# A cross-attention block's 64 units, written out as one pipeline across two layers

### What does this kernel compute?

```python
def _cross_attention(q_in, kv_in, wq, bq, wk, bk, wv, bv, wo, bo, bias_k, bias_v):
    qh = (q_in @ wq + bq).reshape(b, q_len, H, K)
    kh = (kv_in @ wk + bk).reshape(b, t, H, K)
    vh = (kv_in @ wv + bv).reshape(b, t, H, K)
    kh = jnp.concatenate([kh, jnp.broadcast_to(bias_k, (b, 1, H, K))], axis=1)
    vh = jnp.concatenate([vh, jnp.broadcast_to(bias_v, (b, 1, H, K))], axis=1)
    weights = jax.nn.softmax(jnp.einsum('bqhk,bthk->bhqt', qh, kh) / scale, axis=-1)
    return jnp.einsum('bhqt,bthk->bqhk', weights, vh).reshape(b, q_len, H * K) @ wo + bo
def _forward(x, xf_1, xf_2, ...):
    x = x + _cross_attention(_layer_norm(x, ...), xf_1, ...)   # layer 1
    x = x + _cross_attention(_layer_norm(x, ...), xf_2, ...)   # layer 2
    h = _layer_norm(x, ...)
    return x + jax.nn.gelu(h @ w_fc1 + b_fc1, approximate=False) @ w_fc2 + b_fc2
```

### What does the change do?

The loops over the layers and over the units are gone on all engines; each engine's program runs 65 slots, written out one after the other. The front of unit 32, the first of layer 2, is in the same slot as the back of unit 31, the last of layer 1 (before they were two slots). The normalization of the next layer's groups is now in slots 30, 31, 32 and 33. The rows of biases for a layer are set in slot 29. Offsets that came from loop registers are constants.

```diff
+            LAST = NL * UNITS
-            def turning(L, at, last):
-                if at == 0:
-                    return L, G - 1
-                if last and at > LASTP + 1:
-                    return L + 1, at - LASTP - 2
+            def norm_at(n):
+                k, at = n // UNITS, n % UNITS
+                if n <= 0:
+                    return 0, G - 1 + n
+                if at >= UNITS - 2:
+                    return k + 1, at - UNITS + 2
+                if k >= 1 and at <= 1:
+                    return k, at + 2
                 return None
-            def slots(e, L, slot):
-                slot(L, L * UNITS, 0, L * HP, None, False)
-                with e.Fori(0, UNITS // OLD - 1) as i:
-                    for u in range(OLD):
-                        slot(L, L * UNITS + i * OLD + u + 1, u + 1, L * HP + i * 2 + (u + 1) // G, i * 2 + u // G, False)
-                i = UNITS // OLD - 1
-                for u in range(OLD):
-                    slot(L, L * UNITS + i * OLD + u + 1, u + 1,
-                         L * HP + i * 2 + (u + 1) // G if u < OLD - 1 else None, i * 2 + u // G, True)
+            def bridged(n):
+                return n >= 1 and (n - 1) % UNITS >= UNITS - G
...
-                    with e.Fori(1, SETS // 2) as i:
-                        for a in range(2):
-                            m = i * 2
-                            e.wait_ge(w_split, m + a - 1)
-                            e.wait_ge(bw_done, m + a - 1)
-                            load(m + a, a)
+                    for m in range(2, SETS):
+                        e.wait_ge(w_split, m - 1)
+                        e.wait_ge(bw_done, m - 1)
+                        load(m, m % 2)
...
-                    with e.Fori(0, NL) as L:
+                    for L in range(NL):
                         norm_lo(e, norm, L, G - 1)
-                        split(L * HP + 1, 1)
-                        with e.Fori(0, HP // 2 - 1) as i:
-                            for a in range(2):
-                                split(L * HP + i * 2 + 2 + a, a)
-                        split(L * HP + HP, 0)
+                        for m in range(L * HP + 1, (L + 1) * HP + 1):
+                            split(m, m % 2)
                         for g in range(G - 1):
                             norm_lo(e, norm, L + 1, g)
...
-                    def slot(L, n, at, pair, hp, last):
+                    def slot(n):
+                        front, back, pair = n < LAST, n >= 1, n // G
+                        norm_now, norm_before, bridge = norm_at(n), norm_at(n - 1), bridged(n)
...
-                        if norm_now is not None and bridge and front:
-                            e.wait_ge(ptb_out, L * G + at - LASTP)
+                        if norm_now is not None and back and front:
+                            if bridge:
+                                e.wait_ge(ptb_out, Lb * G + gb + 1)
+                                e.wait_ge(bw_out, Lb + 1)
                             norm_turn(e, norm, *norm_now, PROJ[2:])
...
-                    with e.Fori(0, NL) as L:
-                        slots(e, L, slot)
+                    for n in range(LAST + 1):
+                        slot(n)
...
+                            if Lb + 1 < NL:
+                                bias_rows(Lb + 1)
...
+                    def bias_rows(L):
+                        e.memset(BWT[:, :, :], 0.0).then_inc(bwt_sum, 1)
+                        e.wait_ge(bwt_sum, L * BWTN + 1)
+                        e.tensor_copy(BWT[:, :, H + 1], PM[:, L * LNP + 4:L * LNP + 6]).then_inc(bwt_sum, 1)
...
-                    with e.Fori(0, NL) as L:
-                        e.memset(BWT[:, :, :], 0.0).then_inc(bwt_sum, 1)
-                        e.wait_ge(bwt_sum, L * BWTN + 1)
-                        e.tensor_copy(BWT[:, :, H + 1], PM[:, bass.ds(L * LNP + 4, 2)]).then_inc(bwt_sum, 1)
-                        slots(e, L, slot)
+                    bias_rows(0)
+                    for n in range(LAST + 1):
+                        slot(n)
```

More of the change, by code:

```diff
@@ L41 @@
 ROWS_M = C_B1 + 8
-OLD = 8
 def program(nc, x, ctx_in, mask, wall, vech, vecm, b_fc2, qw, kw, vw, ow, out_b, w1, w2, b2, out):
@@ L216, in program @@
             BWTN = HP + 2
-            LASTP = OLD - G
             vec_in = sem("vec_in")
@@ L297, in split @@
                                                 WHI[a][:, j, :, :].bitcast(F32), ALU.subtract)
-                        e.tensor_tensor(E2[a][:, :, :], EA[:, bass.ds(2 * m, 2), :], EB[:, bass.ds(2 * m, 2), :],
+                        e.tensor_tensor(E2[a][:, :, :], EA[:, 2 * m:2 * m + 2, :], EB[:, 2 * m:2 * m + 2, :],
                                         ALU.subtract)
-                        e.tensor_copy(PB[a][:, :, :], PH[:, :, bass.ds(2 * m, 2)]).then_inc(w_split, 1)
+                        e.tensor_copy(PB[a][:, :, :], PH[:, :, 2 * m:2 * m + 2]).then_inc(w_split, 1)
                     e.wait_ge(e_made, 3)
@@ L317, in _ @@
                 def _(e):
-                    def slot(L, n, at, pair, hp, last):
-                        g, a, ab = at % G, (at // G) % 2, ((at - 1) // G) % 2
-                        front, back = pair is not None, hp is not None
+                    def slot(n):
+                        g, a, ab = n % G, (n // G) % 2, ((n - 1) // G) % 2
+                        front, back, pair = n < LAST, n >= 1, n // G
+                        L, Lb, gb = n // UNITS, (n - 1) // UNITS, (n - 1) % G
                         toks = slice(g * GTOK, (g + 1) * GTOK)
-                        norm_now, bridge = turning(L, at, last), last and at > LASTP
+                        norm_now, norm_before, bridge = norm_at(n), norm_at(n - 1), bridged(n)
                         if front:
@@ L326, in slot @@
                                 e.wait_ge(w_split, pair + 1)
-                            if at < G:
-                                e.wait_ge(norm.lo, (L * G + at + 1) * DC)
+                            if n % UNITS < G:
+                                e.wait_ge(norm.lo, (L * G + g + 1) * DC)
                             for j, half, done, free in ((0, 1, q_done, v_out), (1, 0, k_done, k_out)):
[L331 to L339, removed]
+                                if j == 1 and norm_before is not None:
+                                    e.wait_ge(norm.scaled, (norm_before[0] * G + norm_before[1] + 1) * DC)
+                                if j == 1 and bridged(n - 1):
+                                    e.wait_ge(ptb_out, (n - 2) // UNITS * G + (n - 2) % G + 1)
+                                    e.wait_ge(bw_out, (n - 2) // UNITS + 1)
                                 for h in range(2):
@@ L367, in slot @@
                             else:
-                                e.wait_ge(norm.scaled, ((L + 1) * G + G - 2) * DC)
-                            gb = at - LASTP - 1
+                                e.wait_ge(norm.scaled, (norm_before[0] * G + norm_before[1] + 1) * DC)
                             for p in range(GT):
@@ L373, in slot @@
                             if gb == 0:
-                                e.wait_ge(bwt_sum, (L + 1) * BWTN)
+                                e.wait_ge(bwt_sum, (Lb + 1) * BWTN)
                                 for c in range(DC):
@@ L385, in slot @@
                                     i = e.matmul(bank[3 + h][:, p * P:(p + 1) * P],
-                                                 V[(at - 1) % 2][:, p, h * K:(h + 1) * K],
+                                                 V[(n - 1) % 2][:, p, h * K:(h + 1) * K],
                                                  PRT[:, h * GT + p, :], start=True, stop=True)
@@ L390, in slot @@
                             values(1)
-                        if at == 0:
+                        if n == 0:
                             e.wait_ge(k_out, 2 * n + 2)
@@ L423, in slot @@
                             if bridge:
-                                e.wait_ge(bw_out, L + 1)
-                                e.wait_ge(ptb_out, L * G + at - LASTP)
+                                e.wait_ge(bw_out, Lb + 1)
+                                e.wait_ge(ptb_out, Lb * G + gb + 1)
                             for j in range(2):
@@ L431, in slot @@
                                     if bridge:
-                                        e.matmul(dst, PTT[:, (at - LASTP - 1) % 2, ts], BW[:, :], start=True, stop=False)
+                                        e.matmul(dst, PTT[:, gb % 2, ts], BW[:, :], start=True, stop=False)
                                     for h in range(2):
@@ L465, in _, with slot @@
                     e.wait_ge(ctx_lo, G * DC)
-                    with e.Fori(0, NL) as L:
-                        slots(e, L, slot)
+                    for n in range(LAST + 1):
+                        slot(n)
                 @block.scalar
                 def _(e):
[L471 to L474, removed]
+                    def slot(n):
```

(30 more changed lines are left out.)

### What does the profiler show before the change?

How to read it: one execution, slowest core, us unless ns; L and a number is a source line. 1 busy time by engine, 2 the same in 40 slices (tenths; PEclk the granted TensorE clock), 3 DMA queues, 4 the chain that set the end, 5 groups by cost and what they waited for, 6 DMA issues and landing times. The chain is left out here.

```text
span 1511.0 us, 29462 instructions
## 1 busy us (share of the span) xinstructions
PE 1426.2 (94%) x11575; PEld 1274.8 (84%) x11575; DVE 895.5 (59%) x1929; ACT 626.1 (41%) x1053; POOL 340.7 (23%) x322
## 2 busy tenths in 40 slices
PE   4999999999999899999999999998898999997898
PEld 3899899899998778988998999986787888887787
DVE  6566567566666646666665666665523377776422
ACT  4533344334333543433343344343422336666521
POOL 4201101101011111101101011020754035555654
PEclk8999999999999979999999999997899999999899
DMA  5000000000000000000000000000000000001000
GB/s 169 29 29 1 30 5 25 30 1 29 29 2 29 1 30 1 29 29 1 29 1 30 29 1 29 29 1 1 25 0 8 0 1 1 0 0 60 4 28 28
DMA packets 28991, 30.42 MB, mean 20 GB/s; under 512 B 651, under 2 KB 28883, under 8 KB 28883
## 3 DMA queue, kind: packets, MB, share of 16 engines
q1 hardware_dynamic: 28658, 28.72, 6.0%
q10 hardware_dynamic: 226, 0.10, 0.0%
HBM read 26.72 MB, written 2.10 MB: 19 GB/s over the span
## 5 line engine op out<-in xcount | busy, mean ns | idle before, releaser
L296 POOL TENSOR_TENSOR WLO<-W,WHI 128x512 fp32r<-128x512 f32 x68 | 85.1, 1283 | 793.5 <-DVE WHI L623 793.5
L168 PE MATMUL bank<-SRC_HI,WHI 128*128 128x512 f32 (+1 forms) x576 | 233.4, 405 | 18.5 <-issue 14.6
L169 PE MATMUL bank<-SRC_LO,WHI 128*128 128x512 f32 (+1 forms) x576 | 231.9, 403 | 0.0
L170 PE MATMUL bank<-SRC_HI,WLO 128*128 128x512 f32 (+1 forms) x576 | 231.5, 402 | 0.0
L570 DVE STREAM_TRANSPOSE PRT<-PR 32x256 f32<-32x256 f32 x512 | 223.3, 436 | 8.4
L591 DVE TENSOR_TENSOR CLO<-bank,CHI 128x512 fp32r<-128x512 f32 x128 | 88.2, 691 | 159.3 <-ACT CHI L502 159.1
L478 ACT ACTIVATE QT<-bank,PB 128x512 f32<-128x512 f32 x128 | 88.2, 690 | 209.2 <-PE bank L170 209.2
L168 PE MATMUL bank<-WHI,CHI 128*128 128x256 f32 x512 | 155.2, 303 | 0.0
L168 PE MATMUL bank<-WHI,SRC_HI 128*128 128x256 f32 x512 | 149.4, 292 | 0.0
L168 PEld LDWEIGHTS bank<-SRC_HI,WHI 128*128 128x128 f32 x576 | 111.2, 193 | 42.7 <-issue 15.4
L170 PE MATMUL bank<-WHI,CLO 128*128 128x256 f32 x512 | 145.6, 284 | 0.0
(11 more groups left out here) (182 smaller groups left out, 2976.5 us busy)
## 6 DMA issues: line engine op xcount, KB each, us to landing
W<-in_wall SPq DMA_DIRECT2D x18, 1024.0 KB, 5.6
V<-in_ctx SPq DMA_DIRECT2D x4, 512.0 KB, 5.5
X<-in_x SPq DMA_DIRECT2D x4, 512.0 KB, 6.5
mlp_w<-in_w SPq DMA_DIRECT2D x2, 1024.0 KB, 7.4
out<-X SPq DMA_DIRECT2D x4, 512.0 KB, 3.0
W<-in_qw SPq DMA_DIRECT2D x1, 256.0 KB, 3.9
W<-in_kw SPq DMA_DIRECT2D x1, 256.0 KB, 4.1
W<-in_vw SPq DMA_DIRECT2D x1, 256.0 KB, 4.9
```

Of the source, the lines that this page charges most:

```text
L168: e.matmul(dst, a_hi, b_hi, start=start, stop=False, **kw)
L169: e.matmul(dst, a_hi, b_lo, start=False, stop=False, **kw)
L170: return e.matmul(dst, a_lo, b_hi, start=False, stop=stop, **kw)
L296: i = e.tensor_tensor(WLO[a][:, j, :, :], W[a][:, j, :, :], WHI[a][:, j, :, :].bitcast(F32), ALU.subtract)
```

### How long did it take before?

| what | value |
|---|---|
| time, median of 3 runs | 1509.54 us |
| the profiled execution's own time (its span) | 1511.0 us |
| PE busy | 1426.2 us (94%) |
| DVE busy | 895.5 us (59%) |
| ACT busy | 626.1 us (41%) |
| POOL busy | 340.7 us (23%) |
| mean granted clock of TensorE | 0.966 |
| instructions | 29,462 |
| DMA queue of instructions (q8, q14) | 88 packets, 1.44 MB, and 19 packets, 0.16 MB |

### What happened to the run time?

New time over old: 0.9761, so faster.

The changed kernel takes 1475.35 us (median of 4, 1474.63 to 1475.47) against 1510.59 us before (median of 4): a ratio of 0.9761, with a 95% interval of 0.9747 to 0.9774, so 35.2 us faster. The profiled execution has a span of 1473.7 us (1511.0 before), 37.3 us less. It took 1475.47 us by its time, 1.8 us more than its span; by the same measure the profiled execution of the kernel before took some 1512.8 us (an estimate), near the longest of its four runs (1509.41 to 1513.08 us), so 2 us of the 37.3 us are the spread of the kernel before.

The account below looks back on a forecast made before the run. TensorE was taken to bound this part, with everything else hidden behind it. 14.6 + 9.2 + 6.9 + 8.4 - 1.5 = 37.6 us saved, so about 1,472 us, range 1,464 to 1,484 us.

Parts of the forecast that it names:

- the four waits put down to "issue": Before a unit's first query projection, at the eight-unit loop's jumps back: TensorE's four gaps of about 3.7 us go, saving 14.6 us.
- the slow clock after the gaps: After each of the four gaps, half clock for some microseconds: 2.3 us of slowed work each, 9.2 us saved.
- 6.9 us of waits and 8.4 us of half clock: At the layers' boundary, where the old kernel drains: both go with the next unit's projections put in there.
- The charge of 1.5 us: Second unit of layer 2: group 3's normalization meets the next weights' rounding ahead of CLO, costing an estimated 1.5 us.
- The strongest other side: Long straight code suffers fetch gaps too, eight costing 48 us; with a stalling boundary near 1,535 us; slower given 0.03.

### Why was the prediction right?

The main cause, first: TensorE is the busy engine throughout both layers, and the jumps back of its loop over eight units made it stop four times for about 3.65 us, each time followed by some microseconds at half clock. With these loops written out on TensorE alone, and nothing else changed, the kernel took 1488.04 us, a ratio of 0.9847 (0.9825 to 0.9869): by the ratios 23.1 of the 36.1 us that the whole change saved (35.2 us by the medians). The rest, about 12.7 us, is the boundary of the two layers, where TensorE waited and then worked at half clock because the last unit's second half had no projections beside it: with the loops written out but the layers still drained the kernel took 1487.93 us (0.9845), against 1475.35 us (0.9761) with the last unit of layer 1 and the first of layer 2 in one slot.

Point by point:

- The forecast said that the four waits put down to "issue" are the loop's jumps and go. They went. That they are instruction fetch was a reading; it now rests on three things. TensorE's branch itself lasts 5.4 us, while its jump in the MLP's loop, at which no packet of instructions moved, took 0.21 us. At each long branch a packet of 16 KB of instructions does move. And the branch's time depends on what the DMA queues carry: in the changed kernel with the loops put back on TensorE at the old place, moving the 1 MB load of weights by two units brought the branch from 5.2 to 3.4 us and the kernel from 1498.69 to 1481.77 us; the packet came 0.9 to 1.1 us after the start of the branch instead of 2.6 to 2.8 us. What the branch does in the 2.4 to 2.8 us after the packet isn't shown. The Trainium skill, page "Runtime: NRT & Kernel Launch", section "Instruction fetch mechanics", says that fetching ahead is purely sequential and that a taken branch to instructions not held on the engine has to fetch them by DMA first. The traces agree: 16 KB packets of instructions on a queue of their own, 3.3 to 5.5 us for a jump back over eight units, and 0.21 us for one over the MLP's shorter body.
- For the slow clock after the gaps the forecast took 9.2 us in all, 2.3 us each. The units with a jump lost 22.4 us in all, 14.6 us of it waiting, so the slow clock cost 7.8 us. The term was 1.4 us too large. It also isn't a constant: with the loops put back into the changed kernel, one of four gaps of 3.2 to 3.4 us left the clock untouched (the unit took 17.84 us, the others 19.24 to 20.38 us). With the jumps one slot earlier, gaps of 1.77 and 1.80 us took the clock down, and gaps of 1.45 and 1.67 us did not.
- For the boundary it took 6.9 us of waits and 8.4 us of half clock, less 1.5 us for a new delay. The three units there take 14.6 us less, against 13.8 us forecast. TensorE's waits there were 7.8 us before (the 6.9 us and one of 0.9 us that the sum left out) and are 1.1 us after; that is 6.7 us, so 7.9 us are the clock. Of the 6.9 us, 3.0 us are put down to "issue" like the jumps, but are none: they end 0.1 us after VectorE's eight transposes (3.58 us from 526.31 us on), so that part belonged to the drain, where the sum had it.
- The charge of 1.5 us was for the rounding of the next weights on VectorE, which now comes ahead of CLO (the rest of the attention output, for which the output projection waits) in the second unit of layer 2. It was the right mechanism and too large. In the kernel after, VectorE's timeline there (start, us, instruction) is:

```profile
542.64 1.22 DVE L613 CAST WHI<-W 128x2048 fp32r<-128x2048 f32 x1
543.77 1.28 DVE L581 TENSOR_TENSOR CLO<-bank,CHI 128x512 fp32r<-128x512 f32 x2
```

and TensorE's is:

```profile
545.11 0.39 PE L167 MATMUL bank<-WHI,CHI 128*128 128x256 f32 x1 [0.84 <-DVE CLO L581]
```

The rounding stands right ahead of CLO and takes 1.2 us; 0.84 us of waiting came through, and the clock stayed at 1.00. That the rest fell into time that the unit had to spare is a reading.
- The strongest other side was that long straight code would have the same gaps. It has none: in 65 slots without a loop no wait of TensorE from 60 to 1,012 us is before a query projection. The fetch of about 16 KB for each unit goes on beside the work, even with the weights loading (61 packets in that stretch).
- One thing was left out: the layer loop jumps back too, and TensorE's branch took 3.4 us there. It cost nothing that shows: TensorE has no wait put down to it, as the branch started while queued work still ran, and writing that loop out as well changed the time by 0.1 us (1488.04 and 1487.93 us), far inside the intervals.

The sum was 37.6 us, the spans show 37.3 us and the timed runs 35.2 us (34.1 to 38.2 us by the interval). The terms' errors are 1.4 us too much for the clock after the jumps and 0.8 us too little for the boundary, and partly cancel. That the sum meets the spans within 0.3 us is in part luck, since 2 us of their difference are the spread of the kernel before; the time itself came out 3.4 us above the 1,472 us forecast.

### What carries over to other kernels?

Where one engine bounds the kernel and its loop body is long, look at the duration of its own branch in the trace, not only at the idle time: a jump back here took TensorE's sequencer 3.3 to 3.7 us, and 5.2 to 5.5 us when a large load was under way at that moment. All but 1.8 to 2.0 us of that was idle time of the engine, and often some time at half clock followed. Here writing the loops out on the bounding engine alone brought as much as writing them out on all; the other engines could keep theirs. If code can't be written out, move large loads away from the jump: with the loads two units later, four jumps cost 6.4 instead of 20.5 us by the spans (5.1 instead of 24.6 us by the ratios).

### What did the runs show of the hardware that was not expected?

- A 16 KB fetch of instructions waits while weights come in on another queue, 1.8 us for a load of 1 MB. At the same place of the same loop the branch took 5.2 to 5.4 us with the load and 3.3 to 3.7 us without, and its packet came 2.6 to 2.8 us and 0.9 to 1.1 us after its start.
- TensorE's sequencer was ahead of its matmuls by 1.8 to 2.0 us at full clock (a branch of 5.4 us left a gap of 3.6 us, one of 3.5 us a gap of 1.5 us). At the layer loop's jump, after a stretch at a clock of 0.52, the queued work covered all 3.4 us.
- The length of a gap alone did not decide what became of the clock. With the jumps one slot earlier, gaps of 1.77 and 1.80 us took the granted clock from full (2.4 GHz) to half (1.2 GHz); with the loads moved, gaps of 1.71 and 1.75 us left it full, and so did one gap of 3.31 us with the jumps and the loads at their old place. The Trainium skill, page "TensorE: Matmul & The Clock Gate", section "What's actually happening", says that the gate follows how busy TensorE has lately been and runs free of the kernel's start; the spread between nearly equal gaps agrees with that.
